# Earlier and reordered loads, spread degree chains, and first steps moved across stage borders in a four-stage graph kernel

### Which function is being tuned?

```python
x = x + gnn0(_layernorm(x), adj, gamma, beta, W_self, W_neigh)
x = x + ffn0(_layernorm(x), ...)    # causal attention, then 8 experts of which 2 are chosen per row
x = x + gnn1(_layernorm(x), nodemask, adj, W)    # masked attention weighted by adj
x = x + ffn1(_layernorm(x), ...)    # a shared MLP and 4 small experts of which 2 are chosen

def gnn0(x, adj, gamma, beta, W_self, W_neigh):
    xn = (x - mean) * rsqrt(var + 1e-5) * gamma + beta
    s_out, s_in = rsqrt(sum(adj, 1)), rsqrt(sum(adj, 2))      # 0 where the sum is 0
    L = eye - s_out[:, :, None] * adj * s_in[:, None, :]
    return softplus(xn @ W_self + (L @ xn) @ W_neigh)
```

### What was edited?

- The first transfers are reordered. ScalarE's queue loads the first group of `x`, the identity alone (not the whole table), and the weights; SyncE's queue takes the rest of `x` and of `adj` in turn, in the order in which groups need them. The rest of the table is loaded behind them.
- Degrees are computed in three chains instead of four (groups 0 and 1, 2 to 7, 8 to 15). The parts of a chain stand in different steps: TensorE's column sums and VectorE's row sums and copies one step before the scaling (of the last chain one load's sums two steps before), the logarithm and exponential behind ScalarE's normalisation, the scaling at the end of the step.
- Attention's first two groups have their statistics and roots, and the first its normalised rows, in stage 1's last steps; so does VectorE's set-up of constants. TensorE waits for the end of stage 1 two steps later.
- The early plan becomes two pieces, at steps 18 and 19 of stage 2 instead of 16.
- Stage 4 normalises two groups, not three, within stage 3, and its explicit load of a ScalarE function table is dropped.
- PSUM banks of stage 1 are assigned in another order.

```diff
         nb_ps = bank("nb_ps")
         pre_ps = [bank("pre_ps0"), bank("pre_ps1")]
+        adjT_ps = bank("adjT_ps", (P, 2, P))
         deg_ps = bank("deg_ps", (P, T))
+        zT_ps = bank("zT_ps")
...
-        chunk_at = {max(1, first + 1): n for n, (first, last) in enumerate(c.chunks)}
+        chains = [(0,), (1,), (2, 3)]
+        begin = [max(1, c.chunks[loads[0]][0]) for loads in chains]
...
+            def across_of(n):
+                eng.wait_ge(c.adj_in[n], 64)
+                return eng.tensor_reduce(across[:, slots(n)], c.adj[:, slots(n), :], AX, ALU.add)
             def degrees(n):
-                cols, at = slots(n), n * 9
-                eng.wait_ge(c.adj_in[n], 64)
-                eng.tensor_reduce(across[:, cols], c.adj[:, cols, :], AX, ALU.add).then_inc(dchain, 1)
-                eng.wait_ge(colsum, n + 1)
+                cols, at = slots(*chains[n]), n * 9
+                across_of(chains[n][-1]).then_inc(dchain, 1)
+                eng.wait_ge(colsum, chains[n][-1] + 1)
                 eng.tensor_copy(deg[:, 1, cols], deg_ps[:, cols]).then_inc(dchain, 1)
...
+            def scales(n):
+                cols, at = slots(*chains[n]), n * 9
                 eng.wait_ge(lns, 2 * n + 2)
...
-                if isinstance(i, int) and i in chunk_at:
-                    degrees(chunk_at[i])
...
+                if isinstance(i, int) and i == G:
+                    c.first_sums(eng)
+                if isinstance(i, int) and i == G + 1:
+                    c.first_shift(eng)
+                if isinstance(i, int) and i == G + 2:
+                    c.second_sums(eng)
...
+                if isinstance(i, int):
+                    for n, first in enumerate(begin):
+                        if i == first:
+                            scales(n)
+                        if i == first - 2 and len(chains[n]) > 1:
+                            across_of(chains[n][0])
+                        if i == first - 1:
+                            degrees(n)
+                    if i == 0:
+                        weights()
...
+                if isinstance(i, int) and i == G:
+                    c.first_roots(eng)
+                if isinstance(i, int) and i == G + 2:
+                    c.second_roots(eng)
...
+                if isinstance(i, int) and i in begin:
+                    degrees(begin.index(i))
...
+                if isinstance(i, int) and i == G + 1:
+                    c.first_rows(eng)
...
-        EARLY_AT = 16
+        EARLY_AT = G + 2
...
+        def first_sums(eng):
+            eng.wait_ge(c.a_x_ok, 2)
+            for t in range(GT):
+                statistics_of(eng, 0, 0, t)
+            moments_of(eng, 0, 0)
...
+        def second_sums(eng):
+            for t in range(GT):
+                statistics_of(eng, 1, 1, t)
+            moments_of(eng, 1, 1)
+            setup(eng)
...
+                if isinstance(i, int) and i == EARLY_AT + 1:
+                    c.early_slots(eng)
...
+                if isinstance(i, int) and i == EARLY_AT:
+                    c.early_sums(eng)
...
-                if isinstance(i, int) and i == EARLY_AT:
-                    c.early_plan(eng)
...
-            eng.wait_ge(s.ready, 8)
-            eng.wait_ge(c.a_sp_ok, G)
+                if isinstance(i, int) and i == 2:
+                    eng.wait_ge(s.ready, 8)
+                    eng.wait_ge(c.a_sp_ok, G)
...
-    LOADED, PREPARED = U, 3
+    LOADED, PREPARED, NORMALISED = U, 3, 2
...
-        for g in range(PREPARED):
+        for g in range(NORMALISED):
             if isinstance(slot, int) and slot == min(summed_at(g) + 8, SLOTS + 3):
...
-        eng.preload_act_table_set("exp_and_others")
         eng.wait_ge(s.cleared, 12)
...
-            if live(g) and not prepared(g):
+            if live(g) and not prepared(g, NORMALISED):
                 eng.wait_ge(s.rstd_ok, 3 * g + 3)
...
-        c.chunks = [(0, 2), (2, 6), (6, 10), (10, 16)]
+        c.chunks, c.x_chunks = [(0, 2), (2, 8), (8, 12), (12, 16)], [(0, 1), (1, 3), (3, 9), (9, 16)]
...
-        loads = [(c.tab[:], dram["tab"])]
+        loads = [(c.ident, dram["tab"][:, T_ID:T_ID + P])]
...
+                load_adj(0)
+                load_x(1)
+                load_adj(1)
+                load_x(2)
+                load_adj(2)
+                load_adj(3)
+                load_x(3)
...
+                first, last = c.x_chunks[0]
+                act.dma_start(c.x[:, first * GT:last * GT, :], x_rows[:, first * GT:last * GT, :]).then_inc(c.x_in[0], 16)
+                for to, of in loads:
+                    act.dma_start(to, of).then_inc(c.weights_in, 16)
                 first_stage.scalar(act)
```

More of the change, by code:

```diff
@@ L178, in graph_conv, with slots, weights @@
         lg_ok = sem("a_lg_ok"); sp_ok = sem("a_sp_ok"); x_ok = sem("a_x_ok")
-        chunk_at = {max(1, first + 1): n for n, (first, last) in enumerate(c.chunks)}
[L182 to L186, removed]
+        chains = [(0,), (1,), (2, 3)]
+        begin = [max(1, c.chunks[loads[0]][0]) for loads in chains]
+        def slots(*loads):
+            return slice(c.chunks[loads[0]][0] * GT, c.chunks[loads[-1]][1] * GT)
         def run(eng, body):
-            pipeline(eng, body, LAG, unroll=U, lead=c.chunks[-1][0] + 2 - LAG)
+            pipeline(eng, body, LAG, unroll=U, lead=begin[-1] + 3 - LAG)
         stage = Memory()
         def vector(eng):
-            eng.wait_ge(c.weights_in, c.weights_count)
-            eng.tensor_tensor(w_sum[:], c.w_self[:], c.w_neigh[:], ALU.add).then_inc(w_ok, 1)
-            eng.tensor_scalar(w_minus[:], c.w_neigh[:], -1.0, None, ALU.mult).then_inc(w_ok, 1)
-            def degrees(n):
-                cols, at = slots(n), n * 9
-                first, last = c.chunks[n]
-                eng.wait_ge(c.adj_in[n], 64)
-                eng.tensor_reduce(across[:, cols], c.adj[:, cols, :], AX, ALU.add).then_inc(dchain, 1)
-                eng.wait_ge(colsum, n + 1)
+            def weights():
+                eng.wait_ge(c.weights_in, c.weights_count)
+                eng.tensor_scalar(w_minus[:], c.w_neigh[:], -1.0, None, ALU.mult).then_inc(w_ok, 1)
+                eng.tensor_tensor(w_sum[:], c.w_self[:], c.w_neigh[:], ALU.add).then_inc(w_ok, 1)
+            def across_of(n):
+                eng.wait_ge(c.adj_in[n], 64)
+                return eng.tensor_reduce(across[:, slots(n)], c.adj[:, slots(n), :], AX, ALU.add)
+            def degrees(n):
+                cols, at = slots(*chains[n]), n * 9
+                across_of(chains[n][-1]).then_inc(dchain, 1)
+                eng.wait_ge(colsum, chains[n][-1] + 1)
                 eng.tensor_copy(deg[:, 1, cols], deg_ps[:, cols]).then_inc(dchain, 1)
@@ L235, in body @@
                     if isinstance(g, int):
-                        for n, (first, last) in enumerate(c.chunks):
+                        for n, (first, last) in enumerate(c.x_chunks):
                             if g == first:
@@ L289, in body @@
                     if isinstance(g, int):
-                        for n, (first, last) in enumerate(c.chunks):
-                            if g == first:
+                        for n, loads in enumerate(chains):
+                            if g == c.chunks[loads[0]][0]:
                                 eng.wait_ge(dchain, 9 * n + 9)
@@ L305, in degrees @@
             def degrees(n):
-                cols = slots(n)
+                cols = slots(*chains[n])
                 eng.wait_ge(dchain, 9 * n + 4)
@@ L348, in body @@
                 b = q % 2
-                if isinstance(i, int) and i in chunk_at:
-                    degrees(chunk_at[i])
+                if isinstance(i, int):
+                    for n, loads in enumerate(chains):
+                        for k, load in enumerate(loads):
+                            if i == begin[n] - len(loads) + k:
+                                need(eng, dchain, 9 * n - 7)
+                                degrees(load)
                 if isinstance(i, int) and i == 1:
@@ L470, in slot_table, with early_sums @@
         step(eng, eng.scalar_tensor_tensor(c.source[:, first:last], slots, float(P), row[:, first:last], ALU.mult, ALU.add), between)
-    def early_plan(eng):
+    def early_sums(eng):
         whole(eng, cut[:, 0:2])
@@ L477, in early_plan, with early_slots @@
         step(eng, eng.tensor_tensor(coef[:, 0:NE - 1], base[:, 1:NE], base[:, 0:NE - 1], ALU.subtract))
+    def early_slots(eng):
         slot_table(eng, 0, EARLY, NE - 1)
@@ L518, in plan @@
     c.fill_pads, c.count_early, c.count_rows, c.read_early, c.read_counts = fill_pads, count_early, count_rows, read_early, read_counts
-    c.early_plan, c.late_plan, c.pad_dead, c.pad_region = early_plan, late_plan, pad_dead, pad_region
+    c.early_sums, c.early_slots, c.late_plan, c.pad_dead, c.pad_region = early_sums, early_slots, late_plan, pad_dead, pad_region
 def attention(nc, c, sem_of):
@@ L664, in sync, with x_tile, statistics_of, moments_of @@
```

(110 more changed lines are left out.)

3 lines of the change are left out of this document (removed).

### What does the profiler show before the change?

The page is one execution under the profiler, slowest core; times in us unless marked ns, Lnnn a source line. Parts: engine busy times, 40 slices in busy tenths (PEclk is TensorE's granted clock), DMA queues, the critical chain, the costliest instruction groups (busy, mean ns, idle before and its releaser), DMA issues.

```text
span 1007.1 us, 26681 instructions
## 1 busy us (share of the span) xinstructions
PE 863.0 (86%) x8354; PEld 721.5 (72%) x8355; DVE 709.2 (70%) x2432; ACT 584.6 (58%) x1456; POOL 460.0 (46%) x610
## 2 busy tenths in 40 slices
PE   1889578888888766899999999987599999899987
PEld 1778467877777666899999999987355656555654
DVE  2677577778777745877777777875377878678753
ACT  1566557667667533456665565654366666567553
POOL 2565512476677657766565655556121212112100
PEclk9897799889889956999999999999599999899999
DMA  9700000011111113324432224211102121211000
GB/s 236 215 2 1 1 2 2 23 40 34 39 34 42 41 46 93 92 73 101 102 92 58 60 62 142 64 48 38 45 1 64 33 64 33 64 32 42 12 22 21
DMA packets 75800, 55.74 MB, mean 55 GB/s; under 512 B 28370, under 2 KB 69287, under 8 KB 75559
## 3 DMA queue, kind: packets, MB, share of 16 engines
q1 hardware_dynamic: 64359, 32.73, 12.9%
q0 software_dynamic: 8448, 17.45, 5.2%
q10 hardware_dynamic: 2880, 4.19, 1.6%
HBM read 31.65 MB, written 22.69 MB: 54 GB/s over the span
## 4 chain that ended last, share of the span: by engine, by line
PE 64%; DVE 19%; issue 6%; ACT 4%; POOL 4%; DMA 1%; SPq 1%; DVEq 1%; ACTq 0%; POOLq 0%
PE d_ps L1301 18%; PE d_ps L1309 9%; PE e_ps L1853 5%; PE b_ps L1099 3%; PE e_ps L1857 3%; PE e_ps L1928 3%; PE e_ps L1926 2%; PE b_ps L1082 2%; PE e_ps L1884 2%; DVE b_mx L786 2%; PE d_ps L1292 2%; DVE b_s_sb L790 2%; PE b_ps L1062 1%; PE b_ps L1109 1%; PE b_ps L1073 1%
## 5 line engine op out<-in xcount | busy, mean ns | idle before, releaser
L1301 PE MATMUL d_ps<-d_rT,d_ws 128*128 128x128 f32 x1632 | 209.8, 279 | 8.4 <-DVE d_ws L1369 4.7
L1301 PEld LDWEIGHTS d_ps<-d_rT,d_ws 128*128 128x128 f32 x1632 | 196.4, 194 | 11.7 <-DVE d_ws L1369 5.2
L1203 POOL DMA_INDIRECT rows<-d_y,d_home x136 | 133.3, 980 | 114.7 <-DVE d_home L1365 82.1
L915 POOL DMA_INDIRECT rows<-b_flat,b_slot x112 | 110.5, 987 | 33.7 <-issue 32.7
L1309 PE MATMUL d_ps<-w,d_hid 128*128 x816 | 115.0, 277 | 1.0 <-DVE d_hid L1378 0.9
L1374 DVE SCALAR_TENSOR_TENSOR d_u<-d_th,d_ps 128x384 f32<-128x384 f32 x136 | 75.1, 553 | 49.4 <-ACT d_th L1339 48.0
L1326 ACT ACTIVATE d_y<-d_ps 128x128 f32<-128x128 f32 x136 | 37.7, 277 | 124.2 <-PE d_ps L1309 116.3
L1309 PEld LDWEIGHTS d_ps<-w,d_hid 128*128 128x128 f32 x816 | 102.8, 193 | 2.6 <-issue 2.6
L1511 POOL TENSOR_SCALAR e_minus<-e_mv 128x4 f32<-128x4 f32 x32 | 7.4, 231 | 212.6 <-DVE e_mv L1504 212.5
L1520 ACT ACTIVATE e_z<-x,e_shift,e_rstd 128x128 f32 (+1 forms) x128 | 52.7, 482 | 49.3 <-POOL e_shift L1516 49.3
L1378 DVE SCALAR_TENSOR_TENSOR d_hid<-d_u,d_ps 128x384 f32<-128x384 f32 x136 | 75.3, 554 | 5.7 <-PE d_ps L1301 0.6
(11 more groups left out here) (295 smaller groups left out, 2053.0 us busy)
## 6 DMA issues: line engine op xcount, KB each, us to landing
d_rows<-rows SPq DMA_DIRECT2D x136, 65.0 KB
e_got<-rows SPq DMA_DIRECT2D x16, 512.0 KB, 4.0
out<-x SPq DMA_DIRECT2D x16, 256.0 KB, 2.3
w<-in_w SPq DMA_DIRECT2D x1, 2728.0 KB
rows<-d_y,d_home POOLq DMA_INDIRECT x136
rows<-b_flat,b_slot POOLq DMA_INDIRECT x128, 2.4
masked<-in_nodemask SPq DMA_DIRECT2D x16, 128.0 KB
adj<-in_adj SPq DMA_DIRECT2D x8, 128.0 KB
```

The source lines that it names most:

```text
L915: eng.indirect_dma_start(c.routed, bass.IndirectOffsetOnAxis(ap=slot[:, par, k, t:t + 1], axis=0), flat[:, par, t, :], None).then_inc(scat ...
L1203: eng.indirect_dma_start(c.dram["rows"], bass.IndirectOffsetOnAxis(ap=home[:, g % (2 * U):g % (2 * U) + 1], axis=0), y[:, q, :], None).the ...
L1301: m = eng.matmul(out[:, cols], ws[:, b, k, cols], rT[:, b], start=True, stop=True)
```

### How fast was the old version?

| what | before |
|---|---|
| time, median of 3 runs (lowest to highest) | 1007.63 us (1004.89 to 1010.53) |
| profiled execution: time, span | 1008.87 us, 1007.1 us |
| busy: TensorE matmul, VectorE, ScalarE, GpSimd | 863.0, 709.2, 584.6, 460.0 us |
| mean granted TensorE clock, share of full speed | 0.932 |
| chain that ended last, by engine | TensorE 64%, VectorE 19%, issue 6%, ScalarE 4%, GpSimd 4%, DMA 1% |
| first 20 us: share of the 16 DMA engines, rate | 0.96, 237 GB/s |
| stage 1's last VectorE instruction ends | 114.98 us |
| early plan on VectorE, first instruction begins to last one ends | 347.17 to 351.87 us |

### Faster or slower?

Faster: a run takes 3.3% less time than it did.

| | before | after |
|---|---|---|
| time, median of 4 runs each (lowest to highest) | 1006.26 us (1001.93 to 1010.53) | 972.25 us (969.11 to 977.20) |
| ratio of the two, 95% interval | | 0.9667 (0.9602 to 0.9732) |
| profiled execution: time, span | 1008.87, 1007.1 us | 969.59, 967.8 us |
| mean granted TensorE clock, share of full speed | 0.932 | 0.971 |
| busy: TensorE matmul, VectorE, ScalarE, GpSimd | 863.0, 709.2, 584.6, 460.0 us | 844.0, 710.8, 580.9, 460.4 us |

A forecast was written before the change was run, and what follows sets the result against it. The prediction held that one engine's chain of waits, not its total work, sets the pace in the places changed. Its terms summed to 31 us, of which it kept 29 as some waits would shift engines: 979 us, 967 to 993.

The forecast's parts named there:

- Start: Stage 1's beginning: short identity load and weights ahead of most of x bring the first neighbour product some 9 us sooner.
- Degree chains: Stage 1: three chains after the first group lose some 12 us; spreading waits and scaling between groups takes back 6 us.
- Handover: Stage 1 to attention, 11.6 us in one chain: moving first-group statistics, roots, rows and set-up earlier gains 8 us.
- Early plan: Before the experts: its small VectorE steps hold up a group for 4.7 us; in the drain they meet idle time, 4 us.
- Head of the last stage: ScalarE's wait, normalisation and table load before the first group's copy are moved or dropped, gaining 4 us of 5.4.
- The strongest way to the other side: Late adjacency on the single queue stalls VectorE and first groups, late plan delays experts: about 1013 us; slower given 0.03.

### Why was the prediction right on the time, and where its steps were off?

The kernel took 972.25 us where 979 (967 to 993) was forecast, and the main mechanism was the forecast one: single chains of waits were shortened, and not the work of any engine. (The forecast speaks of four places and lists five.) Cutting the two profiled executions at the same events gives the main cause in numbers: 5.1 us sooner at the first neighbour product, 8.1 between it and the last one, 7.3 at the entry to attention, 6.5 from the last rotation to the first expert and 5.2 at the head of the last stage, 32.2 us in all, beside 34.0 between the medians. That the sum came so near is in part luck: the start and the handover gave 4.6 us less than their terms, and the chains, the plan and the head of the last stage gave 5.8 more than theirs, the chains for another reason than the forecast's.

**Start: forecast 9 us, measured 5.1, and the step was incomplete.** The forecast was that the first group would run as its data land. The weights were in time (VectorE used them at 9.4 us), but the second degree chain, now over six groups, stands ahead of the first group's transposes in TensorE's program order: its adjacency landed at 13.6 us, its column sums took 5.3 us more, and VectorE's copies and statistics behind them 2.7. With that chain cut so that two groups came first, the first product started at 15.3 us instead of 21.7, 11.4 us sooner than in the kernel before. It was no gain: with one chain more behind it, the last product moved from 96.0 to 100.7 us. The order of the transfers is worth more than the 5 us that the first product shows: with the old order put back and the larger second chain kept, the last product of stage 1 came 10.7 us later and the kernel took 988.7 us, because the long second chain needs its adjacency early (it landed at 25 us).

**Degree chains: forecast 6 us from spreading, measured 8.1, by another cause.** The number was near and the reason wrong. The forecast put three chains at some 12 us, from gaps between products of 8.4 us with a chain and 4.6 without. The undisturbed gap is 4.3 us, and a chain also lengthens the step behind it (to 5.1, 5.3 and 5.9 us), so the three cost some 18 us. With every chain put back in one piece at the head of a step, the last product came only 0.7 us later, at 96.7 us. The hold-up above the undisturbed 4.3 us a step is 8.2 us for the last chain in one piece and 8.1 us spread over four steps. TensorE's sums (1.96 us for each of two loads) and VectorE's sums and scaling stay on the path of the steps that they were moved to, as those engines work in order. The 8.1 us come from the count: three chains stood behind the first product before, one does now, and the groups 2 to 7 are dealt with ahead of it. With groups 2 to 7 cut into two chains, so that two stood behind the first product, the way from there to the last one took 85.4 us instead of 74.4, and 8.7 of these 11 us lay in the three steps behind the first product. Start and chains are thus two sides of one choice: 15 us forecast for both, 13.2 measured.

**Handover: forecast 8 us, measured 7.3.** Right at the entry. With the first steps of attention put back behind the border, 17.7 us instead of 10.4 passed from the last product to the first rotation, and 6.8 us of the 7.3 were still there five groups later; at the last rotation 3.7 were, at a granted clock of 0.99 against 0.97. One of the 7.3 us is no step of the first group: a cast in VectorE's set-up took 1.17 us in the kernel before, beside a GpSimd addition, and 0.19 us in its new place. A function table load of ScalarE, 1.28 us, came onto the chain in place of the moved steps.

**Early plan: forecast 4 us, measured 6.5.** The place was right and the size low. With the plan put back into step 16 the stretch from the last rotation to the first expert grew from 43.9 to 51.3 us, 7.4 us for 4.7 us of VectorE instructions. With the plan out of the way the chain runs in large part over GpSimd's scatters of rows; with the plan it runs over VectorE and over TensorE. In the kernel before TensorE was busy for 3.6 of the 8 us around the plan, and its granted clock fell from 1.00 there to 0.52 in the 8 us behind. With the plan put back the clock was 0.66 on average over the stretch, and matmul lines on the chain took 1.85 and 2.03 us instead of 0.99 and 1.15. The lower of TensorE's two clocks (1.2 and 2.4 GHz) cost something there because the chain ran over it: a kernel with the plan in its later place and a clock of 0.72 in the same stretch still took 44.2 us.

**Head of the last stage: forecast 4 us of 5.4, measured 5.2.** The mechanism was right, the size a little low, and nothing was given back: with the head put back, the second group's copy was 6.5 us later and the last update of `x` 6.9 us later, counted from the last expert (at a granted clock of 0.96 in that stage against 0.98). The Trainium skill's page "ScalarE: Activation LUTs", section "What ACT_TABLE_LOAD costs", states about 1283 ns for the load; the trace shows 1.28 us. No other table load stands in its place: none lies between the last expert's copy at 669.3 us and that stage's first exponential at 674.9.

**What is not claimed for the change.** These are the 5.6 us in the middle of attention and 1.6 us in the last stage. All profiled kernels run the same instructions between the first and the last rotation. They took 210.6 us at a granted clock of 0.93 both before and with the old transfers put back, 201.4 at 0.99, 204.3 and 205.0 at 0.97, 206.9 at 0.95, and 214.5 and 214.8 at 0.91: the order is that of the clock, and not of what was put back. What set the clock there isn't shown, and part of these microseconds may belong to the change: over whole runs the mean granted clock was 0.932 to 0.954 in fourteen runs of the kernel before and 0.956 to 0.971 in the four of the changed one. These differences blur the medians of kernels with one part put back (973 to 989 us), so the parts are read here between events of the traces. The new order of PSUM banks was not put back alone, and what it is worth isn't known.

**The strongest way to the other side** was a late adjacency that stalls VectorE, and a late plan that starts the experts late; its price of about 1013 us was given without a working. The first did come, in part: VectorE and TensorE waited for the adjacency until 13.6 us. The second did not: the first expert came 43.9 us after the last rotation, sooner than before.

### What carries over to other kernels?

Look for the places where one chain of short waits over several engines holds the pipeline, at borders of stages above all, and move the head of the next stage in front of the border: at the head of the last stage the gain stayed whole to the end (6.9 us), at the entry to attention 6.8 of 7.3 us stayed for five groups. Fewer chains behind the first product helped here, and taking a chain apart did not, as its pieces landed on engines that set the pace of the steps they were moved to. Measure such parts between equal events in two traces, as a time that swings by some us with the clock hides a part of 5 us.

### What did the runs show of the hardware?

In these traces a small VectorE instruction can take as long as a large GpSimd one beside it. In the changed kernel's timeline (start us, us) VectorE's product of two 128 x 64 tiles takes 1.27 us and ends as GpSimd's addition to `x` ends:

```profile
58.30 1.27 POOL L325 TENSOR_TENSOR x<-x,a_lg 128x512 f32<-128x512 f32 x1 [0.57 <-DVE a_lg L281]
58.39 1.27 DVE L226 TENSOR_TENSOR a_sq<-a_sq,a_safe 128x64 f32<-128x64 f32 x1
```

With the chains in one piece the same instruction starts clear of any GpSimd addition and takes 0.23 us:

```profile
54.97 0.23 DVE L226 TENSOR_TENSOR a_sq<-a_sq,a_safe 128x64 f32<-128x64 f32 x1
```

The spread chain paid 1 us for its new neighbour. With the second chain cut in two, the product of two 128 x 32 tiles took 1.19 us from 35.60 us on, beside a GpSimd addition of 1.27 us from 35.48 on. The Trainium skill's page "SBUF — State Buffer", section "SBUF: two separate sides", says that VectorE and GpSimd share a pair of SBUF ports, which a VectorE instruction with two SBUF inputs and a GpSimd instruction that reads SBUF hold in turn, each for its whole length; the first two rows agree, as VectorE's product ends 0.1 us after the addition.

In the changed kernel TensorE's column sums on the second chain ran at 55 ns each (96 in 5.29 us from 13.61 us on), later ones at 31 ns (64 in 1.96 us from 38.80 us on). The profile lists a granted clock of 1.00 in both stretches; at the start of this program that column did not tell the two apart.
